# Moving the residual addition of two attention layers from VectorE to GpSimd

### What does this kernel compute?

```python
def _interact(x, wq, wv, wr):
    b, f, e = x.shape
    d = e // H
    q = jnp.einsum('bfe,oe->bfo', x, wq).reshape(b, f, H, d)
    v = jnp.einsum('bfe,oe->bfo', x, wv).reshape(b, f, H, d)
    scores = jnp.einsum('bihd,bjhd->bhij', q, q) / d ** 0.5
    attn = jax.nn.softmax(scores, axis=-1)
    out = jnp.einsum('bhij,bjhd->bihd', attn, v).reshape(b, f, e)
    return jax.nn.relu(out + jnp.einsum('bfe,oe->bfo', x, wr))
...
dnn_out = _dnn(all_input, (dnn_w0, dnn_w1, dnn_w2), (dnn_b0, dnn_b1, dnn_b2))
...
for i in range(ATT_LAYERS):
    att = _interact(att, att_wq[i], att_wv[i], att_wr[i])
...
return jax.nn.sigmoid(linear_out + dnn_out + att_out).squeeze()
```

### What does the change do?

The additions of the 11 units of the first layer stay on VectorE. Those of the other 22 go to GpSimd's queue, in the same step b, behind the step's diagonal and normalisation. Ahead of each GpSimd waits for its own last diagonal and normalisation, and behind it for the addition itself.

```diff
-        def dve_add(dve, u):
+        def add_residual(engine, u):
             flat = lambda t: t.rearrange("p s g f -> p (s g f)")
-            nc.vector.tensor_tensor(flat(mixed), o_dense[E:P].rearrange("p s x -> p (s x)"),
+            engine.tensor_tensor(flat(mixed), o_dense[E:P].rearrange("p s x -> p (s x)"),
                                     flat(qr[u % QR_RING][E:P]), ALU.add).then_inc(res_added, 1)
...
-            if part == 1 and k is not None:
+            if part == 1 and k is not None and first(k):
                 dve.wait_ge(o_in, O_IN * (k + 1))
                 if k:
                     dve.wait_ge(x_relued, k)
-                dve_add(dve, k)
+                add_residual(nc.vector, k)
+
+        def norms(b):
+
+            return sum(0 <= u < units and mixed_at(u) < b for u in range(first_slot, slots))
 
         def pool_heads(pool, b):
...
                 pool_norm(pool)
+            u = at(b, add_at)
+            k = None if u is None else added(u)
+            if k is not None and not (first(k)):
+                pool.wait_ge(o_in, O_IN * (k + 1))
+                if k:
+                    pool.wait_ge(x_relued, k)
+                if pool_diags(min(b, banks - 1)):
+                    pool.wait_ge(diag_pool, pool_diags(min(b, banks - 1)))
+                pool.wait_ge(normed, norms(b))
+                add_residual(nc.gpsimd, k)
+                pool.wait_ge(res_added, k + 1)
```

### What does the profiler show before the change?

The page is one execution under the profiler, slowest core; times in us unless marked ns, Lnnn a source line. Parts: engine busy times, 40 slices in busy tenths (PEclk is TensorE's granted clock), DMA queues, the critical chain, the costliest instruction groups (busy, mean ns, idle before and its releaser), DMA issues. The chain is left out here.

```text
span 596.3 us, 16960 instructions; the slowest of 8 cores (588.5 to 596.3 us)
## 1 busy us (share of the span) xinstructions
PE 501.3 (84%) x6988; PEld 442.3 (74%) x6988; DVE 386.5 (65%) x535; ACT 356.4 (60%) x594; POOL 253.2 (42%) x244
## 2 busy tenths in 40 slices
PE   0488877788798999889999999993869997999996
PEld 0377766667687888778887878782768997799995
DVE  4544466576677878657887878775957867444430
ACT  2435455466677687757878777765734548444443
POOL 5545656488465667546676666671000000000000
PEclk9998879899899999989999999995899998999999
DMA  6464726375653535764444444420199487493000
GB/s 125 69 138 75 148 52 159 70 148 115 145 140 88 125 91 103 199 157 92 112 103 120 100 115 95 116 64 19 51 302 349 109 166 288 143 350 127 0 1 1
DMA packets 87941, 74.07 MB, mean 124 GB/s; under 512 B 62535, under 2 KB 77000, under 8 KB 85624
## 3 DMA queue, kind: packets, MB, share of 16 engines
q1 hardware_dynamic: 78136, 62.79, 42.0%
q10 hardware_dynamic: 7968, 8.39, 5.0%
q0 software_dynamic: 1760, 1.81, 2.1%
HBM read 47.96 MB, written 8.07 MB: 94 GB/s over the span
## 5 line engine op out<-in xcount | busy, mean ns | idle before, releaser
L337 POOL TENSOR_TENSOR m_diag<-m,minus_diag 117x468 fp32r<-117x468 f32 x152 | 162.7, 1080 | 120.2 <-DVE m L652 118.1
L542 PE MATMUL psS<-q_heads,q_bd 128*117 128x156 f32 x1032 | 178.0, 309 | 16.6 <-ACT e_sb L710 7.8
L542 PEld LDWEIGHTS psS<-q_heads,q_bd 128*117 128x117 f32 x1032 | 156.7, 187 | 27.5 <-ACT e_sb L710 11.5
L652 DVE TENSOR_REDUCE m<-psS 117x12 f32<-117x468 f32 x172 | 106.7, 626 | 78.0 <-PE psS L542 62.4
L973 PE MATMUL ps<-xT,w_part 128*128 128x256 f32 x960 | 126.5, 292 | 17.7 <-DVE w_part L900 15.1
L973 PEld LDWEIGHTS ps<-xT,w_part 128*128 128x128 f32 x960 | 121.2, 197 | 23.2 <-DVE w_part L900 15.8
L710 ACT ACTIVATE e_sb<-psS 117x468 f32<-117x468 f32 x172 | 92.2, 564 | 66.1 <-PE psS L551 36.6
L551 PE MATMUL psS<-m_diag,ones_block 117*117 117x468 f32 x172 | 84.2, 489 | 10.1 <-POOL m_diag L337 9.3
L896 ACT ACTIVATE w_part<-w_ring 128x1280 fp32r<-128x1280 f32 x32 | 40.6, 1269 | 62.7 <-PE ps L973 55.5
L900 DVE TENSOR_TENSOR w_part<-w_ring,w_part 128x1280 fp32r<-128x1280 f32 x32 | 47.7, 1491 | 44.5 <-ACT w_part L896 44.4
L578 PEld LDWEIGHTS psO<-e_sb,v_sb 117*32 117x32 f32 x4128 | 49.1, 113 | 33.9 <-issue 26.3
(11 more groups left out here) (63 smaller groups left out, 401.8 us busy)
## 6 DMA issues: line engine op xcount, KB each, us to landing
q_heads<-q_rows SPq DMA_DIRECT2D x132, 78.0 KB
w_ring<-in_dnn_w SPq DMA_DIRECT2D x8, 1280.0 KB, 12.2
w_ring<-in_att_w SPq DMA_DIRECT2D x8, 1280.0 KB, 13.1
q_rows<-qr ACTq DMA_DIRECT2D x66, 117.0 KB
q_bd<-q_rows SPq DMA_DIRECT2D x99, 78.0 KB
o_dense<-o_back SPq DMA_DIRECT2D x186, 39.0 KB
w_ring<-x SPq DMA_DIRECT2D x9, 234.0 KB
wide<-x SPq DMA_DIRECT2D x9, 234.0 KB
```

Of the source, the lines that this page charges most:

```text
L337: engine.tensor_tensor(m_diag[:, b % RING], m[:, b % RING, :].unsqueeze(2).to_broadcast([T, HEADS, F]), minus_diag[0:T, :].unsqueeze(1).to ...
L542: last = nc.tensor.matmul(psS[0:T, b % RING, j * HC:(j + 1) * HC], q_bd[u % Q_RING][:, hf, g].rearrange("p s f -> p (s f)"), q_heads[u % Q ...
L652: nc.vector.tensor_reduce(m[:, b % RING, :], psS[0:T, b % RING, 0:HALF * HC].rearrange("p (h f) -> p h f", h=HEADS), AX_X, ALU.max).then_i ...
```

### What were the times without the change?

| | us |
|---|---|
| median of 3 runs | 594.43 (593.08 to 596.06) |
| profiled execution | 598.06, span 596.3 on its slowest core |
| busy in the span: PE | 501.3 (84%) |
| busy: VectorE (DVE) | 386.5 (65%) |
| busy: ScalarE (ACT) | 356.4 (60%) |
| busy: GpSimd (POOL) | 253.2 (42%) |

### What was predicted before the run?

In the attention stage TensorE was taken as nearest to a limit, in a ring with VectorE, GpSimd and ScalarE. Terms 6 - 4 - 1 gave about 1 us slower: 595.5 us, range 587 to 604 us.

### Faster or slower?

New time over old: 1.0381, so slower.

The changed kernel took 622.27 us, beside 595.24 us for the kernel before in the same comparison: a ratio of 1.0381 (95% interval 1.0306 to 1.0455). By the ratio the change costs 0.0381 x 595 = 23 us. The profiled execution took 619.92 us, with a span of 618.1 us on its slowest core; the mean granted TensorE clock of that core was 0.956, against 0.957 before, so the clock is not the difference. In the experiments they shift again, and the tile names tell the operations.

What follows compares the result with a forecast made beforehand.

Steps and rivals of the forecast that it cites:

- the strongest other side: Longer addition delays a diagonal, then ScalarE's rectifier, about 0.6 us in each of 22 units: 608 us; slower had chance 0.39.
- the ReLU's wait: ScalarE's rectifier delayed after a late diagonal; named only in the case for 608 us, about 0.6 us in most units.
- the sum: Whole kernel: 6 us lost at diagonals, 4 us returned by VectorE, 1 us gained in the tail; about 1 us slower.
- VectorE's freed time: Attention stage: where GpSimd has room, earlier maxima return about 0.3 us each, 13 x 0.3 = 4 us.
- The diagonals behind the addition: GpSimd's queue: diagonals end later behind normalisation and addition, in a third of 19 additions, 6 x 1 = 6 us lost.
- The share of units, a third: Guessed part of the 19 additions ahead of the last three in which the diagonal comes late, counted as 6.
- The delay of 1 us: About 302 us: diagonal ends at 306.8, some 1 us after the 305.4 + 0.5 at which TensorE got on before.
- The tail: End of the kernel: one 1.13 us addition leaves the chain, 1 us gained; the 7.4 us output transfer wait remains.
- The duration on GpSimd: Moved addition of 936 elements, estimated from the diagonal's 1.08 us for 468: about 2.2 us, 22 x 2.2 = 48 us.

### Why was the prediction wrong?

The main cause, outright: an addition that took VectorE 1.35 us takes GpSimd 2.17 us and starts behind GpSimd's diagonal and normalisation, and what waits for it are queues that feed TensorE. Of a loss of 0.0381 x 595 = 23 us about half is ScalarE's. Its ReLU waits in program order for the addition, 29.8 us in place of 6.3 from 200 us on, and holds up the exponentials behind it. With the ReLU alone put two steps later, the changed kernel took 1.0213 of the time before (606.06 us) in place of 1.0381, and TensorE's wait for exponentials fell from 16.9 to 2.1 us. The other half is the time that the addition holds GpSimd, where the diagonals queue: an unused addition on GpSimd, put into the kernel before, cost 12 us by itself (607.12 us, 1.0207), and with the ReLU later and half of each addition left out the loss was gone (592.71 us, 0.9978). The intervals, some 0.007 to either side, don't settle which half is the larger.

- **No change was forecast, 595.5 us, and 608 us for the strongest other side; it came to 622.27 us**, above the range of 587 to 604 us.
- **The step that failed: the ReLU's wait was left out of the sum.** It stood only in the sentence on the other side, joined with the diagonal's delay, at 0.6 us in each of 22 units. The trace of before had the place to read it: from 200 to 410 us ScalarE already waited for VectorE's shorter addition in 7 of 20 units, 6.3 us in all. After the change it waited in 18, 29.8 us in all or some 1.7 us each, and TensorE's idle time for exponentials rose by 16.9 - 5.1 = 11.8 us, where the sum had nothing.
- **VectorE's freed time was counted on to return 4 us, by a guess, and no return shows.** VectorE was off the path: its wait for scores rose from 27.6 to 55.0 us, nearly as much as the 29.7 us of additions taken from it. With ScalarE not waiting on GpSimd in either, the kernel took 1.0207 of the time before with an unused addition of 1.91 us on GpSimd and VectorE still adding, and 1.0213 with VectorE relieved and 2.17 us on GpSimd.
- **The diagonals behind the addition were put at 6 us, and the direct wait grew by 4.7 us (7.5 to 12.2).** The mechanism held; that the size came so near is in part luck. The share of units, a third, was a guess. The delay of 1 us in such a unit was read at one place, and set the new end of a diagonal, 306.8 us, against the end of TensorE's shift that needs it; against the start of that shift, 305.38 us, it is 1.4 us. And in the changed kernel the ReLU's wait covers a part: between the two kernels with the ReLU two steps later, one with the additions on VectorE and one on GpSimd, TensorE's wait for diagonals rose by 8 us (5.9 to 13.9, mean of the eight cores). Left out were the queries: the transfers that wait for the addition stood for 50.6 us in their queue instead of 16.5, the reading of the queries stands behind them, though TensorE's own wait for queries rose little, from 1.3 to 2.2 us in the mean of the eight cores.
- **The tail was to gain 1 us and gained none**: the dense stage to the end took 185.4 us before and 186.1 us after.
- **The duration on GpSimd, 2.2 us by the diagonal's rate, was right**: 2.17 us. Some luck is in it, since the diagonal's 1.08 us were a mean over diagonals some of which were held up; the median diagonal took 0.975 us, and twice that is 1.95. By the shortest addition of each engine the ratio is 2157 to 1126 ns, or 1.92. The Trainium skill, "GPSIMD Engine Reference", section 4.1 "Engine selection", has GpSimd about twice as slow at elementwise operations with two inputs; the trace agrees.

The 12 to 13 us that stay when the ReLU no longer waits are shown to come from the time that GpSimd's addition takes: halved, it costs nothing. How they part between diagonals that queue behind it, VectorE's operations that it holds up, and late queries stays open. With the one diagonal behind it made by VectorE nothing came back (605.02 us): that diagonal took 1.517 us in the mean instead of 0.645, and while TensorE's wait for diagonals fell from 13.9 to 9.8 us in the mean of the eight cores, that for queries rose from 5.3 to 9.8. With the addition cut in two, a step apart, the wait for diagonals stayed at 13.5 us, that for queries rose to 16.6, and the kernel took 616.80 us.

### What carries over to other kernels?

Before an operation moves to a slower engine, list every queue that waits for its result, and read in the trace whether those waits are already there: here ScalarE's wait of 6.3 us for a 1.35 us operation became one of 29.8 us for a 2.17 us operation, while the old engine's freed time became waiting. An engine that is 65% busy (GpSimd before, 133.71 us from 200 to 405 us) is not free if its short operations are links of a tight ring: an addition of 1.18 us cost nothing, one of 2.17 us did. If such a move is made all the same, move the consumers in program order too; here two steps gave back about 10 of 23 us.

### What did the runs show of the hardware?

VectorE's operations with two inputs in SBUF and GpSimd's operations hold each other up. Two places in the timeline of the kernel after show VectorE's two subtractions into `x_part`, beside GpSimd's addition and with GpSimd idle (start, us, engine, operation [idle before]):

```profile
299.77 2.17 POOL L380 TENSOR_TENSOR o_dense<-o_dense,qr 64x936 f32<-64x936 f32 x1 [0.23 <-DVE m L667]
...
300.67 3.11 DVE L323 TENSOR_TENSOR x_part<-x,x_part 64x468 fp32r<-64x468 f32 x2 [0.90 <-ACT x_part L317]
...
316.74 1.30 DVE L323 TENSOR_TENSOR x_part<-x,x_part 64x468 fp32r<-64x468 f32 x2 [0.18 <-ACT x_part L317]
```

They took 3.11 us in place of 1.30. The other way round, GpSimd's normalisation took 1.98 us beside VectorE's addition in the kernel before, and 1.07 us at 310.39 us of the kernel after, with VectorE's addition gone. With VectorE making the diagonal behind each addition, such a diagonal took 0.645 us alone and up to 2.640 us, and GpSimd's addition rose from 2.17 to 2.28 us in the mean. The mean subtraction into `x_part` rose from 0.660 us before to 0.955 us with the additions on GpSimd and the ReLU two steps later. VectorE's row maxima, which read PSUM, stayed at 0.62 to 0.63 us in every run. The Trainium skill, "SBUF — State Buffer", section "Who interferes with whom", says that a VectorE instruction with two SBUF inputs contends with a GpSimd instruction that reads SBUF, and calls the contention on their shared port pair an exclusive lock; the trace agrees, with 1.517 us in the mean for those 19 diagonals of VectorE. Here this worked against moving work between the two engines in either direction.

GpSimd's addition of 64 x 468 took 1.18 us and that of 64 x 936 2.17 us; with one operand as both inputs the longer one took 1.91 us.
